# Token variance ahead of keys and values: squares in fp32 where bands run beside the tiles

### Which function is being tuned?

```python
x = x + _L0_conv_ref(_gn(x), ...)          # group norm, 2 depthwise convolutions, attention, MLP
t = _to_tokens(x)                          # 16 images, 3136 tokens of 96 channels
t = t + _L1_attn_ref(_ln_t(t), ...)        # linear attention; _ln_t is the piece in question
t = t + _L1_ffn_ref(_ln_t(t), ...)

def _ln_t(v, eps=1e-05):
    m = jnp.mean(v, axis=-1, keepdims=True)
    s = jnp.var(v, axis=-1, keepdims=True)
    return (v - m) / jnp.sqrt(s + eps)
```

### What does the change do?

The first 72 tiles (`WHOLE` is 28 x 3 - 40 + 28) leave out `hi3` and `lo3`: `sq3` in fp32 goes straight into four fp32 matmuls, in place of eight bf16 matmuls. The other 40 tiles keep the two parts. The counts that semaphores are waited for shift accordingly, and ScalarE waits for the variance of the tile before ahead of `sq3`.

```diff
+    WHOLE = BT * (BLOCKS - 1) - FIRST_CONV + BT
+        def whole3(t):
+            return t < WHOLE
...
                     if has(s - 1):
                         t = s - 1
-                        wait(pool, n3_hi, t + 1)
-                        wait(pool, n3_var, t)
-                        tt(lo3[:, :], sq3[:, :], hi3[:, :], ALU.subtract).then_inc(n3_lo, 1)
+                        if not whole3(t):
+                            wait(pool, n3_hi, t - WHOLE + 1)
+                            wait(pool, n3_var, t)
+                            tt(lo3[:, :], sq3[:, :], hi3[:, :], ALU.subtract).then_inc(n3_lo, 1)
...
                         wait(act, x3_ok, t + 1)
-                        wait(act, n3_lo, t)
+                        wait(act, n3_lo, t - WHOLE)
+                        wait(act, n3_var, t)
                         ac(sq3[:, :], x3_t(all_ch, t), ACT.Square, scale=C ** -0.5).then_inc(n3_sq, 1)
-                        wait(act, n3_var, t)
-                        ac(hi3[:, :], x3_t(all_ch, t), ACT.Square, scale=C ** -0.5).then_inc(n3_hi, 1)
+                        if not whole3(t):
+                            ac(hi3[:, :], x3_t(all_ch, t), ACT.Square, scale=C ** -0.5).then_inc(n3_hi, 1)
...
-                        wait(pe, n3_lo, t + 1)
+                        if whole3(t):
+                            wait(pe, n3_sq, t + 1)
+                        else:
+                            wait(pe, n3_lo, t - WHOLE + 1)
...
-                        variance(hi3[:, :], lo3[:, :]).then_inc(n3_var, 1)
+                        if whole3(t):
+                            for j in range(NCH):
+                                last = mm(sm_ps[0:CH, VAR + j:VAR + j + 1], sq3[:, chunk(j)], const("spread"), start=True, stop=True)
+                        else:
+                            last = variance(hi3[:, :], lo3[:, :])
+                        last.then_inc(n3_var, 1)
```

### What did one profiled run look like?

The page is one execution under the profiler, slowest core; times in us unless marked ns, Lnnn a source line. Parts: engine busy times, 40 slices in busy tenths (PEclk is TensorE's granted clock), DMA queues, the critical chain, the costliest instruction groups (busy, mean ns, idle before and its releaser), DMA issues. The chain is left out here.

```text
span 2440.7 us, 38536 instructions
## 1 busy us (share of the span) xinstructions
PE 2067.9 (85%) x11748; PEld 1344.8 (55%) x11748; DVE 1738.6 (71%) x3185; ACT 1311.8 (54%) x1706; POOL 1479.3 (61%) x1187
## 2 busy tenths in 40 slices
PE   3022468999998999999999999999869999999984
PEld 2000345666665666666666676666537666666642
DVE  2399877667888667888765655654325678999988
ACT  0021234566665466665666666655412577777784
POOL 0253455677786577876765555544334688888952
PEclk9999678999999899999999999999855799999998
DMA  1554532123232122221111111111021112333335
GB/s 51 122 144 110 142 96 54 36 78 97 80 97 74 39 69 75 70 71 51 52 52 44 44 47 50 36 30 30 17 80 41 34 35 73 97 103 95 97 97 175
DMA packets 122978, 175.98 MB, mean 72 GB/s; under 512 B 26774, under 2 KB 122523, under 8 KB 122779
## 3 DMA queue, kind: packets, MB, share of 16 engines
q1 hardware_dynamic: 122778, 173.53, 25.9%
HBM read 116.24 MB, written 57.19 MB: 71 GB/s over the span
## 5 line engine op out<-in xcount | busy, mean ns | idle before, releaser
L962 DVE SCALAR_TENSOR_TENSOR cv<-pad,taps,cv 128x448 f32<-128x448 f32 x448 | 343.7, 802 | 1.7
L1214 PE MATMUL hid_ps<-mid_y,up 98*128 98x448 f32 x672 | 289.1, 567 | 20.0 <-DVE mid_y L1005 17.7
L745 POOL TENSOR_TENSOR root<-var,consts 112x4 f32<-112x4 f32 x112 | 137.4, 1227 | 231.4 <-DVE var L1024 231.4
L1313 PE MATMUL yz_ps<-h,down 128*97 128x448 f32 x672 | 274.8, 545 | 0.0
L749 POOL TENSOR_TENSOR lo<-sq,hi 97x448 bf16<-97x448 f32 x112 | 115.8, 1034 | 172.4 <-ACT hi L829 172.4
L1103 PEld LDWEIGHTS x_ps<-consts,root 112*97 112x97 f32 x1344 | 168.3, 167 | 90.1 <-issue 63.3
L1537 DVE TENSOR_REDUCE g_top<-g_pre_ps 128x1 f32<-128x1344 f32 x105 | 163.5, 1557 | 67.9 <-PE g_pre_ps L1565 67.9
L818 ACT ACTIVATE h<-hid_ps 128x1344 f32<-128x1344 f32 x112 | 144.6, 1291 | 118.0 <-PE hid_ps L1214 117.3
L861 ACT ACTIVATE sq<-x 97x448 f32<-97x448 f32 x112 | 64.6, 577 | 265.7 <-DVE x L1070 265.7
L1103 PE MATMUL x_ps<-consts,root 112*97 112x112 f32 x1344 | 194.0, 267 | 13.7 <-POOL root L763 9.4
L1444 POOL TENSOR_SCALAR g_h_cut<-g_h 128x448 f32<-128x448 f32 x105 | 144.7, 1378 | 97.7 <-ACT g_h L1485 95.1
(11 more groups left out here) (244 smaller groups left out, 5511.4 us busy)
## 6 DMA issues: line engine op xcount, KB each, us to landing
sx<-in_x SPq DMA_DIRECT2D x336, 56.0 KB, 1.9
xb<-in_x SPq DMA_DIRECT2D x112, 168.0 KB, 3.5
xc<-conv_stream SPq DMA_DIRECT2D x112, 168.0 KB
xin<-in_x SPq DMA_DIRECT2D x112, 168.0 KB
ffn_stream<-x SPq DMA_DIRECT2D x105, 168.0 KB
g_x<-ffn_stream SPq DMA_DIRECT2D x105, 168.0 KB
g_xf<-ffn_stream SPq DMA_DIRECT2D x105, 168.0 KB, 2.6
out<-g_o SPq DMA_DIRECT2D x105, 168.0 KB, 2.5
```

The source lines that it names most:

```text
L745: tt(root3[:, :], var3[:, :], half, ALU.pow).then_inc(n3_pw, 1)
L962: ins = stt(o, src, taps[:, k, at_:at_ + 1], o, ALU.mult, ALU.add)
L1214: last = mm(hid_ps[:, m, 0:T], up[:, 128 * m:128 * m + 128], y2[0:CX, :], start=True, stop=True)
L1313: last = mm(y_ps[0:CM, 0:T], down[:, m, :], h[:, m, :], start=(m == 0), stop=(m == HB - 1))
```

### How fast was the old version?

| what | value |
|---|---|
| median of 3 runs | 2439.04 us (2436.63 to 2441.97) |
| the profiled execution's own time | 2442.63 us |
| its span in the profile | 2440.7 us |
| TensorE busy | 2067.9 us (85%) |
| VectorE busy | 1738.6 us (71%) |
| ScalarE busy | 1311.8 us (54%) |
| GpSimd busy | 1479.3 us (61%) |
| 900 to 1200 us: TensorE, VectorE, ScalarE, GpSimd busy | 289.02, 235.40, 184.07, 225.81 of 300 us |
| 1200 to 1500 us: the same | 298.65, 184.02, 186.22, 170.01 of 300 us |
| L768 GpSimd `lo3`, 112 times | mean 1390 ns |
| L863 ScalarE `hi3`, 60 times between 500 and 1280 us | mean 560 ns |

### What was predicted before the run?

TensorE, nearly full (289.02 of 300 us busy), was taken to bound the kernel where the change acts; +9 us for slots with one convolution or none, -8 and -4 us for those with both, together -3 us: 2436 us, range 2420 to 2455 us.

### What happened to the run time?

The kernel now needs 5.3% more time.

The kernel with the change takes 2567.22 us (median of 4 runs, 2565.19 to 2567.67) against 2437.84 us (4 runs of before, 2436.41 to 2441.97). The ratio is 1.0526 with a 95% interval of 1.0509 to 1.0542: slower by 129 us.

What follows compares the result with a forecast made beforehand.

Steps and rivals of the forecast that it cites:

- The longer sums on TensorE: In each of 72 tiles, four fp32 matmuls take 0.72 us against 0.39 us for eight bf16, 0.33 us more.
- The waits that were to shrink: Two-convolution slots: VectorE's 0.40 us for exponentials, TensorE's 0.22 us before the mixing matmul; TensorE's 0.36 us for GpSimd's root.
- About 17 should win 0.5 us as GpSimd comes free earlier, -8 us: About 17 of 39 slots with both convolutions gain 0.5 us each as GpSimd comes free earlier, -8 us together.
- In the other 22 the earlier product pays the longer sums and about 0.2 us more, -4 us: Other 22 two-convolution slots: VectorE's earlier product before the mixing matmul offsets the longer sums plus about 0.2 us, -4 us.
- The way to the slower side, 2455 us: VectorE's waits only move; 0.33 us counts in two thirds of tiles, 16 us; slower by over 0.2%: chance 0.33.

### Why was the prediction wrong?

The main cause: the change took a subtraction away from GpSimd that kept GpSimd's additions out of the way of VectorE's convolution taps, and TensorE waits for what VectorE makes behind those taps. With that subtraction alone taken out of the kernel before, the time rose from 2437.42 to 2536.74 us, by 99 of the 129 us. Over the 72 tiles TensorE then idled 100.4 us where it had idled 51.7, and the same matmuls kept it busy for 943.9 us in place of 904.6, at a granted clock of 0.93 where it was 0.97.

- **The longer sums on TensorE: right.** The prediction took 0.33 us per tile from the third stage's fp32 matmuls, 24 us if all of it counted, and charged 9 us net for the slots with one convolution or none. The changed kernel shows the same 0.72 us per tile for the sums, and the fp32 sums alone cost 11.4 us (2448.81 against 2437.42 us).
- **The waits that were to shrink: they shrank, and are of little weight.** The prediction had VectorE's wait for ScalarE's exponentials, TensorE's wait ahead of the mixing matmul and its wait for GpSimd's root become shorter. Over the 72 tiles they were 18.7, 9.9 and 3.4 us; after the change the first is gone and the others are 0.4 and 0.6 us.
- **"About 17 should win 0.5 us as GpSimd comes free earlier, -8 us": this step failed.** It priced GpSimd's earlier work as pure gain, and at more than the 3.4 us that TensorE had waited for that root in all. But the additions that came earlier met VectorE's first taps of the slot. In one tile GpSimd's additions ran from 709.60 us on, one right behind the other; VectorE's pair of taps that began with them took 4.10 us in place of 1.27 us, and TensorE then idled 2.95 us for the product behind the taps. Over the tiles of the change its matmuls waited 78.5 us for that product, against 9.6 us before.
- **"In the other 22 the earlier product pays the longer sums and about 0.2 us more, -4 us": this gain was swallowed.** This is another product, the one ahead of the mixing matmul. TensorE's wait for it did fall, by 9.5 us over the 72 tiles. But the fp32 sums alone, with both squares kept, already took it to 3.8 us, so most of the fall is not ScalarE's relief, and in the same slots the product behind the first taps came late: two taps took 2.88 us on average where they had taken 1.16 us.
- **The way to the slower side, 2455 us, missed.** It let the sums count in two thirds of the tiles and VectorE's waits merely move. No term of it held a wait that grows.
- **The clock was not in the sum.** From 600 to 900 us the granted clock fell from 0.97 to 0.87. The same matmul behind the product took 647 ns on average, where it took 574 ns, with TensorE's new idle time in front of it.

The warning was in the profile. The subtraction's mean was 1390 ns, and about 1030 ns where no tap ran beside it; the timeline had it at 2.13 us exactly beside the taps. So it waited for them. The prediction read that time as a saving and did not ask what would stand there next.

That the collision is the cause is shown from both sides. With the subtraction put back, its result unread, the changed kernel took 2452.88 us; with nothing put back, but GpSimd's additions held until the product was made, it took 2431.93 us, 0.9978 (0.9967 to 0.9990) of before. That this lies near the forecast 2436 us does not bear the forecast out: the kernel has one wait more, and what that wait would do to the kernel before was not run.

The Trainium skill's page "SBUF — State Buffer", section "Who interferes with whom", says that a VectorE instruction with two inputs in SBUF contends with a GpSimd instruction that reads SBUF, and that issue order decides which of the two blocks. This trace agrees as far as the blocking goes: the taps, with image and sum in SBUF, took 4.10 us, and the product behind them, with one input in PSUM, took 0.61 us in every slot shown. Whether the order of issue decides, the recorded starts do not show: with the additions held back, one that started at 701.37 us ended at 704.27 us, after two taps that started at 702.01 and ended at 703.28 us.

What stays open: with the subtraction alone taken out the kernel took 2536.74 us, and with the whole change 2567.22 us. Of those 30 us the fp32 sums, measured alone, give 11; the other 19, with the second square gone from ScalarE and a granted clock that is lower still (0.87 against 0.91 from 600 to 900 us), were not taken apart. TensorE idles some 100 us over the 72 tiles in both, so all of the 30 us is in its busy time, 943.9 and 974.4 us. Open, too, is what decides whether taps or additions stand aside.

### What carries over to other kernels?

Before work is taken off an engine that is not the bottleneck, read what its next instructions are and what the other engines do at the moment to which they move up; an operation that takes twice its own time beside another engine's, as the subtraction did here (2.13 against 1.03 us), may be standing aside for it, and its successor may not. Where moved-up work collides, one wait on the event that used to come first can be enough: here it was worth 135 us (2567.22 to 2431.93 us). A forecast that only removes work needs one term for waits that grow.

### What did the runs show of the hardware?

- Two VectorE taps of 1.27 us took 4.10 us beside three GpSimd additions issued back to back (1.13, 1.06 and 1.51 us); the taps did not get in between the first two. Conversely a GpSimd operation of 1.03 us took 2.13 us beside two such taps, 1.10 us more, where both taps together took 1.27 us.
- The recorded starts do not say which of the two stands aside. Among slots in which the GpSimd operation starts within 0.012 us of the tap, the tap was held in 31 of 38 with the addition to `xin` first in line, and in none of 38 with any of three other operations in the subtraction's place.
- In the subtraction's place it did not depend on the type: an fp32 addition in that place gave 2455.26 us, a subtraction into bf16 2456.77 us, and the old subtraction 2452.88 us.
- Where TensorE idled twice as long, its granted clock was lower. Over the 72 tiles it idled 100.0 us at 0.91 in the changed kernel and 100.4 us at 0.93 with the subtraction alone taken out; in the kernel before it was 51.7 us at 0.97, with the subtraction put back 50.2 us at 0.97, with the fp32 sums alone 43.2 us at 0.97, and with the additions held back 46.1 us at 1.00.
